# Gated cross-attention on one core: the queues of the attention stage in another order, the last key tile first, and the Newton step on VectorE

## The chip, the cores and the metric

The kernel runs on one core of a Trainium2 chip. The metric is device time in microseconds (us), the median of several executions. PE stands for TensorE, DVE for VectorE, ACT for ScalarE, POOL for GpSimd and SP for SyncE, here the queue that issues the attention stage's DMAs.

## The reference

For each of 16 batches, 112 rows of x (512 wide) attend to 359 context rows, and in a second softmax to 16 further ones (DCA), over 16 heads of 32. Queries and both kinds of keys are layer-normed inside each head. The result is added to x through a gate; a gated choice between two feed-forward experts follows.

```python
q = _ln((x @ Wq + bq).reshape(b, s1, H, HD), qn_w, qn_b)      # x is layer-normed by row before
kv = jnp.concatenate([y_main @ Wk + bk, y_main @ Wv + bv], axis=-1)
k = _ln(kv[..., :HD], kn_w, kn_b)                             # kv reshaped to heads
v = kv[..., HD:]
ctx = _attn(qT, k, v) + _attn(qT, k_dca, v_dca)               # softmax(q k / sqrt(32)) v, each by itself
x = x + tanh(g_xattn) * (ctx @ Wo + bo)
x = x + tanh(g_ffn) * where(top_expert == 0, expert0(_layernorm(x)), expert1(_layernorm(x)))
```

`_ln` divides by the root of a variance over the 32 elements of a head.

## The kernel before

The program has three stages: `prepare` (weights split in high and low parts, the DCA keys and values), `attend`, and `experts`. Only `attend` is changed.

`attend` is a software pipeline over batches. Each engine runs the same function `body(st)` for steps b = -2 to 16; steps 1 to 12 stand in a loop of two steps a turn (`run_steps`). In step b the parts are: `c`, the attention of batch b; `a`, the rest of the projections and norms of batch n = b+1; `e`, the first projections of batch m = b+2; `d`, the output projection of batch b-1. The order of the calls in `body` is the order on that engine's queue; semaphores join the queues. Nothing else orders the work.

A context has three key tiles, K0 and K1 of 128 rows and K2 of 112, with value tiles V0 to V2; Q is the query tile. The chain of one K or Q tile runs over five queues:

1. PE `project` (six matmuls of 512 columns, high and low parts) into one of three PSUM banks `work0` to `work2`; `BANK_OF` says which use takes which bank. A use waits (`wait_free`) until the bank's user before it has been read.
2. DVE `add_bias` reads the bank into t_kb and frees it; ACT `square`; DVE `head_var` (a sum over each head, and -(v + eps)/2 into t_ve, 16 columns); ACT `guess` (ln, then exp, 16 columns: a first value y of 1/sqrt(v)).
3. POOL `affine`: a Newton step on y (four instructions of 16 columns, written to t_newton and t_r), then three of 512 columns into t_ka: times t_r, times the norm's weight, plus its bias.
4. ACT `high` copies t_ka twice into a stack in f16; POOL `low` writes the rest of t_ka beside it.
5. SP `turn` issues a DMA transpose of the stack into kT or qT.

There is one t_ka and one stack for the K tiles, so each K tile's chain waits for the one before. PE takes the batch's first scores (`tops`) only when all four transposes have landed.

In `attend`, the work on batch b has four groups g of four heads. PE: `tops` (scores in rows of queries, for a maximum of segments), DVE `maxima` (reads them, L707) and `shifts`; PE `turn_shift` (the uses mt0 to mt3 of a bank) and ACT `shift_rows` (back into qT); PE `scores` in three key tiles; ACT `exps` (L880); PE `weigh` (probabilities times values, L1100, into `pv_acc`); DVE `context` (three instructions, L723, L724, L728). The two PSUM banks of `tops` are reused after `maxima`, and `weigh` of a group waits for `context` of the one before. In this text a step is cut into quarters A to D, one to each `scores(st, g, (0, 1))` on PE:

```python
project(st, "V0"); project(st, "V1")                        # A, before the change
turn_rows(st, "cT", ctxn...)                                # A: transposes the context of batch b-1
project(st, "K2"); project(st, "V2")                        # A
pe.wait_ge(s["y_lo_ready"], m + 1); project(st, "K0")       # B: y_lo is the context's low part, by POOL (context_low)
tops(n, npar, 0, 0, 2)                                      # end of C: waits for the transposes of all four tiles
```

Of the kernel before, what the change touches and what calls it, by code (L numbers as in the profile page):

```python
# [24 lines left out]
P = 128  # L25
# [11 lines left out]
W = 3 * P  # L37
# [11 lines left out]
BANK_OF = {"V0": 0, "V1": 1, "cT": 2, "K2": 0, "V2": 1, "mt1": 1,  # L49
# [8 lines left out]
VECTOR_OWN, SCALAR_OWN, POOL_OWN = 30, 10, 40  # L58
# [453 lines left out]
def attend(nc, a, w, rows, norms, kdT, vd_dram, gates, identf, identh, x1_dram, raw, first_in, wg, mask, before):  # L512
    with ExitStack() as ctx:
# [6 lines left out]
        def bank(name):  # L520
# [15 lines left out]
        lnv, newton, offset = (sb(f"t_{n}", [P, H]) for n in ("lnv", "newton", "offset"))  # L536
# [29 lines left out]
                 "var_ready", "rsqrt_ready", "scaled", "affine_ready",  # L566
# [21 lines left out]
        with nc.Block() as block:  # L588
# [64 lines left out]
            def _(dve):  # L653
# [47 lines left out]

                def maxima(b, g, lo, up):
# [35 lines left out]
                def body(st):  # L738
# [23 lines left out]
                    if st.a:  # L762
                        head_var(n, "K2")
# [33 lines left out]
                    if st.e:  # L797
                        row_rstd(m)
                        add_bias(st, m, "Q")
# [19 lines left out]
            def _(act):  # L819
# [55 lines left out]
                def exps(b, g):  # L875
                    at_least(act, s["pv_ready"], b * NG + (g - 1))
                    for k in range(3):
# [18 lines left out]
                def body(st):  # L896
                    n, npar, m = st.b + 1, 1 - st.parity, st.b + 2

                    if st.c:
                        exps(st.b, 0)  # L900
# [7 lines left out]
                    if st.a:  # L908
                        values(st, "V2")
                    if st.e:  # L910
                        row_center(m, st.parity)
# [4 lines left out]
                    if st.a:  # L916
                        square(st, n, "K2")

                    if st.c:
                        exps(st.b, 1)  # L920
                    if st.a:
                        high(n, "K1")
                        guess(n, "K2")
# [7 lines left out]
                    if st.c:  # L931
                        exps(st.b, 2)
                    if st.a:
                        high(n, "K2")
                    if st.e:
# [6 lines left out]
                    if st.c:  # L942
                        exps(st.b, 3)
                    if st.e:
                        high(m, "K0")
                        guess(m, "Q")
                    if st.a:
                        shift_rows(st, "mt0", 0)
                    if st.e:
                        square(st, m, "K1")  # L950

# [3 lines left out]
            def _(pool):  # L955
# [4 lines left out]
                def affine(batch, tile):  # L960
# [34 lines left out]
                def body(st):  # L995
                    n, npar, m = st.b + 1, 1 - st.parity, st.b + 2

                    if st.a:
                        low(n, "Q")

                        ng.tensor_copy(kT[npar][:, :, MAIN:W],
                                       kdT[:, :, one(n, DCA)]).then_inc(s["kd_copied"], 1)
                        affine(n, "K1")

                    if st.a:
                        low(n, "K1")
# [5 lines left out]
                    if st.a:  # L1012
                        low(n, "K2")
                    if st.e:
                        affine(m, "K0")
                    if st.a:
# [5 lines left out]

                    if st.e:
# [629 lines left out]
```

## Time and profile before

| what | value |
|---|---|
| median of 3 runs | 933.91 us (931.33 to 934.06) |
| the profiled execution, its own time | 933.53 us |
| its span | 931.6 us |
| PE busy in the span | 777.9 us (84%) |
| DVE, ACT, POOL busy | 61%, 44%, 53% |
| attention, first scores of step 1 to those of step 14 | 147.68 to 624.61 us |

The span is what the profile covers; the time of the same execution is 1.9 us longer. Busy time is a share of the whole span, and says little of a stage in which queues wait for each other; that is read from the timelines of the engines.

### The profile page before, as it was taken

Reading aid. Unit: us, or ns where it says so; the run is one execution under the profiler, and the core shown is the slowest. Engines: PE = TensorE matmul, PEld = TensorE weight load, DVE = VectorE, ACT = ScalarE, POOL = GpSimd, SP = SyncE. Lnnn points to the kernel's source line nnn. Section 1 sums busy time; section 2 is a strip of 40 time slices with the busy share of each in tenths; the row PEclk is TensorE's granted clock in tenths of the full one; section 3 lists DMA queues with packets and bytes.
Section 4 is the critical chain, followed back from the end, with each engine's and each line's share of the span. In section 5 each row is a group of like instructions: output and inputs, shape, how many; then the busy total and the mean of one; then the engine's idle time right before and its main releaser. Section 6 shows DMA issues by size and latency. Waiting matters only on the chain. (4 is left out here: it accounts for less than half of the span.)

```text
span 931.6 us, 15916 instructions
## 1 busy us (share of the span) xinstructions
PE 777.9 (84%) x4808; PEld 605.0 (65%) x4808; DVE 564.9 (61%) x1242; ACT 413.7 (44%) x835; POOL 497.0 (53%) x701
## 2 busy tenths in 40 slices
PE   3343779899899899899999998997964699999997
PEld 2132457677677677677776767776654487888885
DVE  6942446666766566566657665665626855655652
ACT  3233456465555565564554555654323322222221
POOL 1437866767777667767676777675013212333210
PEclk9766799999999999999998999999955699999999
DMA  8242323334334243333343342423007201111100
GB/s 240 90 127 57 84 55 73 84 66 102 78 68 101 52 94 81 70 74 84 62 101 78 68 100 53 92 59 73 12 21 249 90 12 40 41 40 41 34 23 34
DMA packets 149815, 69.95 MB, mean 75 GB/s; under 512 B 133678, under 2 KB 137774, under 8 KB 149776
## 3 DMA queue, kind: packets, MB, share of 16 engines
q1 hardware_dynamic: 147376, 62.11, 28.5%
q0 software_dynamic: 2400, 7.34, 2.3%
q8 instruction: 22, 0.36, 0.2%
q14 instruction: 17, 0.14, 0.0%
HBM read 29.82 MB, written 8.68 MB: 41 GB/s over the span
## 5 line engine op out<-in xcount | busy, mean ns | idle before, releaser
L707 DVE TENSOR_REDUCE peak<-top 112x24 f32<-112x384 f32 x256 | 130.8, 551 | 143.1 <-PE top L1069 142.8
L880 ACT ACTIVATE p<-score 128x448 f32<-128x448 f32 x192 | 97.6, 543 | 112.6 <-PE score L1086 111.3
L986 POOL TENSOR_TENSOR stack_k<-t_ka,stack_k 128x512 f16<-128x512 f32 (+1 forms) x48 | 55.9, 1165 | 109.7 <-ACT stack_k L849 109.7
L1100 PE MATMUL pv_acc<-v_last,p 128*112 128x66 f32 x512 | 101.8, 281 | 1.5 <-ACT p L880 0.6
L1100 PE MATMUL pv_acc<-v_mid,p 119*112 119x33 f32 x512 | 93.5, 265 | 0.0
L1069 PE MATMUL top<-kT,qT 128*112 128x384 f16 x256 | 73.2, 363 | 23.8 <-DMA kT<-stack_k 21.8
L1333 POOL DMA_INDIRECT out<-x_tile,index x15 | 16.0, 1065 | 132.0 <-DVE x_tile L1414 132.0
L1100 PE MATMUL pv_acc<-v_first,p 128*112 128x33 f32 x512 | 85.8, 250 | 0.0
L1553 PE MATMUL hidden<-up_split,xt_hi 128*128 (+1 forms) x240 | 79.2, 412 | 5.9 <-DVE down_split L1356 4.3
L1100 PEld LDWEIGHTS pv_acc<-v_last,p 128*112 128x112 f32 x512 | 71.4, 179 | 14.3 <-issue 13.5
L1569 PE MATMUL result<-down_split,h_hi 128*128 (+1 forms) x240 | 76.6, 400 | 1.1 <-DVE h_lo L1407 1.1
L1046 PE MATMUL work<-wk_hi,y_hi 128*128 128x512 f32 (+1 forms) x96 | 49.1, 512 | 32.6 <-issue 22.8
L1100 PEld LDWEIGHTS pv_acc<-v_mid,p 119*112 119x112 f32 x512 | 71.9, 180 | 0.0
L1100 PEld LDWEIGHTS pv_acc<-v_first,p 128*112 128x112 f32 x512 | 71.6, 180 | 0.0
L1086 PE MATMUL score<-qT,kT 128*128 128x112 f16 x768 | 65.2, 226 | 7.0 <-ACT p L880 2.4
L971 POOL TENSOR_TENSOR t_ka<-t_kb,t_r 128x512 f32<-128x512 f32 x64 | 67.2, 1049 | 5.0
L871 ACT ACTIVATE qT<-work 8x448 f16<-8x448 f32 x64 | 34.4, 537 | 79.3 <-PE work L1076 78.5
L1086 PEld LDWEIGHTS score<-qT,kT 128*128 128x128 f16 x768 | 51.0, 109 | 28.4 <-ACT p L880 23.4
L975 POOL TENSOR_TENSOR t_ka<-t_ka,row_kn_w 128x512 f32<-128x512 f32 (+1 forms) x48 | 61.0, 1270 | 3.8
L977 POOL TENSOR_TENSOR t_ka<-t_ka,row_kn_b 128x512 f32<-128x512 f32 (+1 forms) x48 | 60.9, 1269 | 3.8
L1069 PEld LDWEIGHTS top<-kT,qT 128*112 128x112 f16 x256 | 30.4, 139 | 40.4 <-issue 24.8
L1553 PEld LDWEIGHTS hidden<-up_split,xt_hi 128*128 128x128 f32 x240 | 45.7, 196 | 16.6 <-issue 6.7
(243 smaller groups left out, 1913.6 us busy)
## 6 DMA issues: line engine op xcount, KB each, us to landing
y_raw<-in_ctxT SPq DMA_DIRECT2D x16, 375.0 KB, 3.4
x_raw<-in_x SPq DMA_DIRECT2D x16, 224.0 KB, 2.9
x_scratch<-x SPq DMA_DIRECT2D x16, 224.0 KB, 3.2
w_raw<-in_W0aT SPq DMA_DIRECT2D x3, 512.0 KB, 6.9
w_more<-in_W0bT SPq DMA_DIRECT2D x3, 512.0 KB, 6.5
vd_scratch<-vd SPq DMA_DIRECT2D x1, 1056.0 KB, 5.9
v_last<-vd_scratch SPq DMA_DIRECT2D x16, 66.0 KB, 2.1
raw_wo<-in_Wo SPq DMA_DIRECT2D x1, 1024.0 KB, 9.1
```

The source lines that it names most:

```text
L707: nv.tensor_reduce(peak[:, g % 2, 0:W // SEG, h], top[h % 2][0:T, 0:W].rearrange("t (s k) -> t s k", k=SEG), AX.X, ALU.max)\
L880: ns.activation(p[g % 2][k][:, :], score[(3 * g + k) % 2][:, 0:G * T], ACT.Exp, scale=SCALE).then_inc(s["exp_ready"], 1)
L971: ng.tensor_tensor(heads(ka[0:m, :]), heads(kbs[k][0:m, :]), r.unsqueeze(2).to_broadcast([m, H, HD]), ALU.mult)\
L975: link(ng.tensor_tensor(heads(ka[0:m, :]), heads(ka[0:m, :]), norms[kind + "_w"][0:m, :].unsqueeze(1).to_broadcast([m, H, HD]), ALU.mult))
L977: ng.tensor_tensor(heads(ka[0:m, :]), heads(ka[0:m, :]), norms[kind + "_b"][0:m, :].unsqueeze(1).to_broadcast([m, H, HD]), ALU.add)\
L986: ng.tensor_tensor(stacks[tile][0:m, :, at:at + HD], heads(ka[0:m, :]), stacks[tile][0:m, :, 0:HD], ALU.subtract).then_inc(s["low_ready"], 1)
L1046: last = nt.matmul(dst, left[i][:, k, cols[0]:cols[0] + m], right[j][:, k, :], start=n == 0, stop=n == len(parts) - 1)
L1069: nt.matmul(top[h % 2][0:T, 0:W], qT[par][:, G * g + h, :], kT[par][:, G * g + h, :], start=True, stop=True).then_inc(s["top_ready"], 1)
L1086: last = nt.matmul(score[(3 * g + k) % 2][:, h * T:(h + 1) * T], kT[st.parity][:, G * g + h, one(k, P)], qT[st.parity][:, G * g + h, :], s ...
L1100: last = nt.matmul(pv[0:T, h * VW:h * VW + width], p[g % 2][k][0:USED[k], cols], v[st.parity][0:USED[k], G * g + h, :], start=k == 2, stop ...
L1553: last = nt.matmul(hidden[j][:, :], (x_hi, x_lo)[x][:, k, :], pick(ups, e, y, k * F + j * HALF, HALF), start=m == 0, stop=m == len(parts) - 1)
L1569: last = nt.matmul(result[:, :], (h_hi, h_lo)[x][:, f, :], pick(downs, e, y, f * C, C), start=m == 0, stop=m == len(parts) - 1)
```

## The change

The numbers of lines in the profile of before are those of the printed functions. Four things are changed.

- `affine` loses its Newton step on POOL (four instructions a tile). A new function `root` on DVE does it in three, and `affine` waits for its semaphore `rooted`.
- K2 is projected first in quarter A, ahead of V0, and its chain moves ahead on every engine; the banks are dealt anew: K2, V1, mt1, xT, Q on bank 0; V0, V2, K0, K1 on bank 1.
- K1's `head_var` and `guess` move from the start of a step to the end of the step before. On ACT `high` and `exps` are interleaved anew; POOL's `context_low` comes ahead of K1's `low` instead of behind it, the copy of the DCA keys behind `affine` of K2.
- On PE the output projection, Q and K1 are cut in two halves, with the third score tile between them.

```diff
-BANK_OF = {"V0": 0, "V1": 1, "cT": 2, "K2": 0, "V2": 1, "mt1": 1,
+BANK_OF = {"K2": 0, "V0": 1, "cT": 2, "V1": 0, "V2": 1, "mt1": 0,
...
+                def root(batch, tile):
...
+                    m, n, k = size_of(tile), place(batch, tile), CHAIN.index(tile) % 2
+                    v, y, r = ves[k][0:m, :], ys[k][0:m, :], rs[k][0:m, :]
+                    dve.wait_ge(s["rsqrt_ready"], n + 1)
+                    link(nv.tensor_tensor(r, y, y, ALU.mult))
+                    link(nv.tensor_tensor(r, r, v, ALU.mult))
+                    nv.scalar_tensor_tensor(out=r, in0=r, scalar=1.5, in1=y, op0=ALU.add, op1=ALU.mult)\
+                        .then_inc(s["rooted"], 1)
...
                     if st.c:
                         maxima(st.b, 1, 2, 4)
                     if st.a:
-                        head_var(n, "K1")
+                        root(n, "K1")
+                        add_bias(st, n, "K2")
                     if st.c:
                         shifts(st.b, 1)
                     if st.e:
                         row_stats(m, st.parity)
+                    if st.a:
+                        head_var(n, "K2")
                     if st.d:
                         low_rows(st, "cT", c_lo, c_hi, s["c_hi_ready"], st.b)
                     if st.a:
-                        add_bias(st, n, "K2")
+                        root(n, "K2")
...
                     if st.e:
+                        root(m, "K0")
                         row_rstd(m)
                         add_bias(st, m, "Q")
...
                     if st.e:
+                        root(m, "Q")
+                    if st.e:
                         add_bias(st, m, "K1")
                     if st.a:
                         maxima(n, 1, 0, 2)
+                    if st.e:
+                        head_var(m, "K1")
...
                     if st.a:
                         high(n, "Q")
+                    if st.c:
+                        exps(st.b, 0, (2,))
+                    if st.a:
+                        square(st, n, "K2")
                         values(st, "V0")
-                        guess(n, "K1")
-                        values(st, "V1")
                     if st.d:
                         high_rows(st, "cT", c_hi, s["c_hi_ready"])
                     if st.a:
+                        guess(n, "K2")
+                        values(st, "V1")
...
-                    if st.c:
-                        exps(st.b, 2)
                     if st.a:
                         high(n, "K2")
+                    if st.c:
+                        exps(st.b, 2, (0, 1, 2))
...
-                    v, y, r = ves[k][0:m, :], ys[k][0:m, :], rs[k][0:m, :]
-                    pool.wait_ge(s["rsqrt_ready"], n + 1)
-                    link(ng.tensor_tensor(newton[0:m, :], y, y, ALU.mult))
-                    link(ng.tensor_tensor(newton[0:m, :], newton[0:m, :], v, ALU.mult))
-                    link(ng.tensor_tensor(newton[0:m, :], newton[0:m, :], offset[0:m, :], ALU.add))
-                    link(ng.tensor_tensor(r, newton[0:m, :], y, ALU.mult))
+                    r = rs[k][0:m, :]
+                    pool.wait_ge(s["rooted"], n + 1)
...
                     if st.a:
                         low(n, "Q")
-
+                        affine(n, "K1")
+                    if st.e:
+                        context_low(m, st.parity)
+                    if st.a:
+                        low(n, "K1")
+                        affine(n, "K2")
...
                         tops(st.b, st.parity, 1, 2, 4)
+                    if st.a:
+                        project(st, "K2")
                     if st.c:
                         scores(st, 0, (2,))
                     if st.a:
                         project(st, "V0")
-                        project(st, "V1")
                     if st.d:
                         pe.wait_ge(s["ctx_ready"], st.b * NG)
                         turn_rows(st, "cT", ctxn[:, :, :].rearrange("t h d -> t (h d)"))
                     if st.a:
-                        project(st, "K2")
+                        project(st, "V1")
                         project(st, "V2")
```

On PE, quarter A of the loop's first step, from the second matmul of `tops` on, before (wk and wv are the weights of keys and values; rows of 112 partitions are K2's, those of 128 here V0's):

```order
L1069 MATMUL top<-kT,qT 112x384
L89 REGISTER_ALU
L1086 MATMUL score<-qT,kT 128x112 x4
L89 ISA
L1046 MATMUL work<-wv_hi,y_hi 128x512
L1046 MATMUL work<-wv_lo,y_hi 128x512
L1046 MATMUL work<-wv_hi,y_lo 128x512
L1046 MATMUL work<-wv_hi,y_hi 128x512
L1046 MATMUL work<-wv_lo,y_hi 128x512
L1046 MATMUL work<-wv_hi,y_lo 128x512
```

and now:

```order
L1103 MATMUL top<-kT,qT 112x384
L89 ISA
L1059 MATMUL work<-wk_hi,y_hi 112x512
L1059 MATMUL work<-wk_lo,y_hi 112x512
L1059 MATMUL work<-wk_hi,y_lo 112x512
L1059 MATMUL work<-wk_hi,y_hi 112x512
L1059 MATMUL work<-wk_lo,y_hi 112x512
L1059 MATMUL work<-wk_hi,y_lo 112x512
L89 REGISTER_ALU
L1120 MATMUL score<-qT,kT 128x112 x4
L89 ISA
L1059 MATMUL work<-wv_hi,y_hi 128x512
```

K2's six matmuls stand ahead of the third score tile, where V0 stood behind it.

On DVE, quarter A of the same step, from the last `maxima` of group 1 on, before:

```order
L707 TENSOR_REDUCE peak<-top 112x24
L706 REGISTER_ALU
L707 TENSOR_REDUCE peak<-top 112x24
L89 ISA
L696 REGISTER_ALU
L697 TENSOR_REDUCE t_r<-t_sq 128x16
L145 REGISTER_ALU
L698 TENSOR_SCALAR t_ve<-t_r 128x16
L714 TENSOR_REDUCE peak<-peak 112x4
L666 ISA
```

and now:

```order
L717 TENSOR_REDUCE peak<-top 112x24
L716 REGISTER_ALU
L717 TENSOR_REDUCE peak<-top 112x24
L706 ISA
L707 TENSOR_TENSOR t_r<-t_y 128x16
L145 REGISTER_ALU
L708 TENSOR_TENSOR t_r<-t_r,t_ve 128x16
L145 REGISTER_ALU
L709 SCALAR_TENSOR_TENSOR t_r<-t_r,t_y 128x16
L89 REGISTER_ALU
L576 ISA
L689 TENSOR_TENSOR t_kb<-work,row_bk 112x512
```

The variance of K1 (two rows on t_r and t_ve) is gone from here; the three rows of `root` for K1 (L707 to L709 of the new file) and the bias of K2 stand between the maxima and the shift.

On POOL, the start of a step from behind `low` of Q, before:

```order
L986 TENSOR_TENSOR stack_q<-t_ka,stack_q 112x16x32
L1001 ISA
L1001 COPY kT<-kdT 128x16x16
L965 REGISTER_ALU
L966 TENSOR_TENSOR t_newton<-t_y 128x16
L145 ISA
L967 TENSOR_TENSOR t_newton<-t_newton,t_ve 128x16
L145 REGISTER_ALU
L968 TENSOR_TENSOR t_newton<-t_newton,t_offset 128x16
L145 REGISTER_ALU
L969 TENSOR_TENSOR t_r<-t_newton,t_y 128x16
```

and now:

```order
L1007 TENSOR_TENSOR stack_q<-t_ka,stack_q 112x16x32
L990 REGISTER_ALU
L992 TENSOR_TENSOR t_ka<-t_kb,t_r 128x512
L996 TENSOR_TENSOR t_ka<-t_ka,row_kn_w 128x512
L145 ISA
L998 TENSOR_TENSOR t_ka<-t_ka,row_kn_b 128x512
L1012 REGISTER_ALU
L1013 TENSOR_TENSOR y_lo<-y_raw,y_hi 128x750
L1007 TENSOR_TENSOR stack_k<-t_ka,stack_k 128x16x32
L990 REGISTER_ALU
```

The copy and the four Newton rows are gone ahead of the three wide rows of `affine` (L992, L996, L998 of the new file), and y_lo stands ahead of stack_k.

## Rows read from the trace of the kernel before

**Rows 1.** Windows: a whole step, a slow stretch; per engine busy us, then PEclk.

```profile
403.51:440.37 36.86, 33.91 (x238) 26.24 (x238) 23.49 (x59) 20.59 (x45) 26.81 (x36) 0.95 0.36 78
...
433.50:437.10 3.60, 3.51 (x13) 2.55 (x13) 3.30 (x10) 2.75 (x7) 2.08 (x2) 0.53 0.37 107
```

**Rows 2.** Timeline, TensorE, one step: start, length, idle before and its releaser.

```profile
403.51 0.56 PE L1086 MATMUL score<-qT,kT 128*128 128x112 f16 x8
...
404.70 0.48 PE L1046 MATMUL work<-wv_hi,y_hi 128*128 128x512 f32 x1
...
407.56 0.55 PE L1054 MATMUL work<-identf,ctxn 112*128 112x112 f32 x4
...
411.67 0.36 PE L1076 MATMUL work<-identf,peak 112*8 112x112 f32 x2 [0.36 <-ACT v_last L888]
...
414.34 0.56 PE L1086 MATMUL score<-qT,kT 128*128 128x112 f16 x8
...
418.37 0.55 PE L1054 MATMUL work<-identf,xn 112*128 112x112 f32 x4
...
420.10 0.47 PE L1046 MATMUL work<-wk_hi,y_hi 128*128 128x512 f32 x1 [1.19 <-issue]
...
424.65 0.56 PE L1086 MATMUL score<-qT,kT 128*128 128x112 f16 x8
...
428.80 0.36 PE L1076 MATMUL work<-identf,peak 112*8 112x112 f32 x2
...
432.61 0.53 PE L1069 MATMUL top<-kT,qT 128*112 128x384 f16 x2 [0.97 <-DMA kT<-stack_k]
...
440.37 0.56 PE L1086 MATMUL score<-qT,kT 128*128 128x112 f16 x8
```

**Rows 3.** Timeline, TensorE: first tops of all; first scores of steps 0, 1, 14, 15.

```profile
103.16 0.86 PE L1069 MATMUL top<-kT,qT 128*112 128x384 f16 x2 [4.91 <-DMA kT<-stack_k]
...
109.68 0.57 PE L1086 MATMUL score<-qT,kT 128*128 128x112 f16 x8 [0.63 <-ACT qT L871]
...
147.68 0.56 PE L1086 MATMUL score<-qT,kT 128*128 128x112 f16 x8
...
624.61 0.56 PE L1086 MATMUL score<-qT,kT 128*128 128x112 f16 x8
...
657.83 0.56 PE L1086 MATMUL score<-qT,kT 128*128 128x112 f16 x8
```

**Rows 4.** Timeline, GpSimd: an affine (first Newton, first and last wide row); one at 441.20.

```profile
408.67 0.22 POOL L966 TENSOR_TENSOR t_newton<-t_y 128x16 f32<-128x16 f32 x1
...
409.87 1.05 POOL L971 TENSOR_TENSOR t_ka<-t_kb,t_r 128x512 f32<-128x512 f32 x1
...
412.35 1.27 POOL L977 TENSOR_TENSOR t_ka<-t_ka,row_kn_b 128x512 f32<-128x512 f32 x1
...
441.20 1.27 POOL L977 TENSOR_TENSOR t_ka<-t_ka,row_qn_b 112x512 f32<-112x512 f32 x1
```

**Rows 5.** DMA issues: line, queue, count, us from issue to landing.

```profile
kT<-stack_k SPq DMA_TRANSPOSE x48, 4.3
```

**Rows 6.** Timeline, VectorE, end of that step and start of the next.

```profile
435.17 0.68 DVE L697 TENSOR_REDUCE t_r<-t_sq 112x16 f32<-112x512 f32 x1
...
437.49 0.69 DVE L689 TENSOR_TENSOR t_kb<-work,row_bk 128x512 f32<-128x512 f32 x1
...
438.09 1.01 DVE L707 TENSOR_REDUCE peak<-top 112x24 f32<-112x384 f32 x2
...
440.57 0.21 DVE L723 RECIPROCAL inv<-pv_acc 112x8 f32<-112x8 f32 x1 [1.47 <-PE pv_acc L1100]
```

**Rows 7.** Timeline, VectorE: instructions with two SBUF operands.

```profile
41.89 0.17 DVE L367 TENSOR_TENSOR r<-r,y 128x16 f32<-128x16 f32 x1
...
416.74 0.29 DVE L728 TENSOR_TENSOR ctxn<-ctx_parts 112x128 f32<-112x128 f32 x1
...
441.27 1.35 DVE L728 TENSOR_TENSOR ctxn<-ctx_parts 112x128 f32<-112x128 f32 x1
```

More of the change, by code:

```diff
@@ L873, in shift_rows, with exps @@
                                   ACT.Copy, scale=-1.0 / UNIT).then_inc(w_free[st.bank(use)], 1)
-                def exps(b, g):
+                def exps(b, g, tiles):
                     at_least(act, s["pv_ready"], b * NG + (g - 1))
-                    for k in range(3):
+                    for k in tiles:
                         n = b * (3 * NG) + (3 * g + k)
@@ L915, in body @@
                         shift_rows(st, "mt1", 1)
-                    if st.a:
-                        square(st, n, "K2")
                     if st.c:
-                        exps(st.b, 1)
+                        exps(st.b, 1, (0, 1))
                     if st.a:
                         high(n, "K1")
-                        guess(n, "K2")
+                    if st.c:
+                        exps(st.b, 1, (2,))
                     if st.e:
@@ L942, in body @@
                     if st.c:
-                        exps(st.b, 3)
+                        exps(st.b, 3, (0, 1))
                     if st.e:
                         high(m, "K0")
+                    if st.c:
+                        exps(st.b, 3, (2,))
+                    if st.e:
                         guess(m, "Q")
@@ L950, in body @@
                         square(st, m, "K1")
+                        guess(m, "K1")
                 run_steps(act, body, chain)
@@ L1023, in body @@
                     if st.e:
+                        affine(m, "K0")
                         low(m, "K0")
@@ L1040, in _, with three @@
                 nt = nc.tensor
-                def three(dst, m, left, right, depth, cols):
+                def three(dst, m, left, right, depth, cols, half=None):
                     parts = [(k, i, j) for k in range(depth) for i, j in ((0, 0), (0, 1), (1, 0))]
+                    mid = len(parts) // 2
                     for n, (k, i, j) in enumerate(parts):
+                        if half is not None and (n >= mid) != (half == 1):
+                            continue
                         last = nt.matmul(dst, left[i][:, k, cols[0]:cols[0] + m], right[j][:, k, :],
@@ L1056, in turn_rows, with project, queries, mix @@
                     last.then_inc(w_ready[st.bank(use)], 1)
-                def project(st, tile):
+                def project(st, tile, half=None):
                     k = int(tile[1])
-                    wait_free(pe, st, tile)
-                    three(work[st.bank(tile)][0:ROWS[k], :], ROWS[k], (y_hi, y_lo), w["w" + tile[0].lower()], KK,
-                          (FIRST_KEY[k],)).then_inc(w_ready[st.bank(tile)], 1)
+                    if half != 1:
+                        wait_free(pe, st, tile)
+                    last = three(work[st.bank(tile)][0:ROWS[k], :], ROWS[k], (y_hi, y_lo), w["w" + tile[0].lower()],
+                                 KK, (FIRST_KEY[k],), half)
+                    if half != 0:
+                        last.then_inc(w_ready[st.bank(tile)], 1)
+                def queries(st, half):
+                    if half == 0:
+                        assert st.bank("Q") == st.bank("xT")
+                        wait_free(pe, st, "Q")
+                        pe.wait_ge(s["x_hi_ready"], st.b + 3)
+                    last = three(work[st.bank("Q")][0:T, :], T, (x_hi, x_lo), w["wq"], KC, (0,), half)
+                    if half == 1:
+                        last.then_inc(w_ready[st.bank("Q")], 1)
+                def mix(st, half):
+                    if half == 0:
+                        assert st.bank("Wo") == st.bank("cT")
+                        wait_free(pe, st, "Wo")
+                        pe.wait_ge(s["c_hi_ready"], st.b)
+                    last = three(work[st.bank("Wo")][0:T, :], T, (c_hi, c_lo), w["wo"], KC, (0,), half)
+                    if half == 1:
+                        last.then_inc(w_ready[st.bank("Wo")], 1)
                 def tops(b, par, g, lo, up):
@@ L1129, in body @@
                         tops(st.b, st.parity, 2, 2, 4)
+                    if st.d:
+                        mix(st, 0)
+                    if st.c:
                         scores(st, 1, (2,))
                     if st.d:
-                        wait_free(pe, st, "Wo")
-                        pe.wait_ge(s["c_hi_ready"], st.b)
-                        assert st.bank("Wo") == st.bank("cT")
-                        three(work[st.bank("Wo")][0:T, :], T, (c_hi, c_lo), w["wo"], KC, (0,))\
-                            .then_inc(w_ready[st.bank("Wo")], 1)
+                        mix(st, 1)
                     if st.e:
@@ L1152, in body @@
                         tops(st.b, st.parity, 3, 2, 4)
+                    if st.e:
+                        queries(st, 0)
+                    if st.c:
                         scores(st, 2, (2,))
                     if st.e:
-                        assert st.bank("Q") == st.bank("xT")
-                        wait_free(pe, st, "Q")
-                        pe.wait_ge(s["x_hi_ready"], m + 1)
-                        three(work[st.bank("Q")][0:T, :], T, (x_hi, x_lo), w["wq"], KC, (0,))\
-                            .then_inc(w_ready[st.bank("Q")], 1)
+                        queries(st, 1)
                     if st.c:
```

29 lines of the change are left out of this document (11 added, 18 removed).

## The prediction

> **What bounds the kernel now.** I read the windows of one step first, then TensorE's timeline of that step, then the starts of all steps. The step from 403.51 to 440.37 us lasts 36.86 us; TensorE is busy 33.9 us of it, VectorE 23.5, GpSimd 26.8, ScalarE 20.6 [rows 1]. The reader is to see that TensorE is nearly always busy, and that its own work is still less than the step. From the starts in the timeline [rows 2]:
>
> - Quarter A runs 403.51 to 414.34. Mt1's turn waits about 0.43 us (the row says 0.36) for ScalarE to read V2 out of the bank. Without it 10.40.
> - Quarter B runs to 424.65. The transposes of x end about 0.39 us after 418.37 (the like group at 407.56 takes that), and K0 starts at 420.10, as its low context part y_lo comes late: 1.34 us. Without it 8.97.
> - Quarter C: 424.65 to 428.80, and then turn and weigh, 2.67 us (411.67 to 414.34), so to 431.47: 6.82. The first tops of the next batch start at 432.61, 1.14 us late, for the transpose of K2.
> - Quarter D runs 432.61 to 440.37, 7.76 us. The same instructions take elsewhere 0.42 (two tops; I take it from their distance to the next work, under the 0.53 of their row) + 1.19 (scores and tops, 403.51 to 404.70) + 1.43 (half of 404.70 to 407.56, two projections) + 0.42 + 2.67 = 6.13. The other 1.63 us are clock: from 433.50 to 437.10 the granted clock is 0.53, about the lower level of 1.2 GHz, after the wait for K2's transpose [rows 1].
>
> Bare work is thus 32.32 us a step and the four losses 4.54. Steps 1 to 13 take 624.61 - 147.68 = 476.93, 36.69 each [rows 3]. So the attention stage is bound by TensorE's order with a chain (K2's norm, by VectorE, ScalarE, GpSimd and a DMA) that ends 1.1 us too late once a step.
>
> **The change, part by part.** I walk one step, 0 being the first scores of quarter A. Bare starts on TensorE are now: K2 at 1.0, V0 2.65, the context's transposes 4.1, V1 4.5, V2 5.9, mt1 7.8, B at 10.4, K0 14.9, C at 19.4, Q ends 23.5, the next batch's tops 26.2, D's scores 26.6, the end 32.3. The number of matmuls stays; halving a product moves them only.
>
> *K2 early, Newton off GpSimd.* An affine on GpSimd took 1.20 (408.67 to 409.87) + 3.75 (to 412.35 + 1.27) [rows 4]. The first part goes; 4.8 us a step leave GpSimd. K1's affine can start behind Q's low part, at about 4.8, and ends at 8.5. ScalarE gets to the high part of the context at about 9.4 and GpSimd's y_lo (1.8 us, between two tiles) ends at about 12.0, against 14.9 to 15.9 when K0 wants it: the 1.34 us go, with 3 us to spare. K1's high part goes behind two exps of quarter B, at 12.7; low to 14.5; K2's affine to 18.4; its high part goes ahead of the exps of quarter C (about 19.6), low ends at 21.3, and the transpose, 4.3 us to landing [rows 5], is there at 25.7. Tops want it at 26.2, or later if A or D is later: the 1.14 us go, with 0.5 to 1.5 us to spare, and with them what follows, the 1.63 us at the lower clock. Mt1's bank is now freed by V1, at about 8.3 in the case below, when mt1 is due at 8.8: 0.43 us go.
>
> *VectorE gets the roots.* One such instruction takes 0.17 us, 0.2 with the gap [rows 7]: 0.6 a root, 2.5 a step, on an engine that is idle 13.4 of 36.9 us [rows 1]. But they stand in its busiest stretch. Tops at 26.2 let the first maxima start 0.4 later; four maxima with their pauses end at 28.5. From the variance of Q to the end of the next maxima VectorE had no pause before, 435.17 to 438.09 + 1.01, 3.9 us [rows 6]; + 0.6 (root of Q) is 33.0. Weigh of D waits for the context in there, about 0.1, and tops' second pair for maxima about 0.25, so the next step starts at 32.7. Then variance of K1 0.8 (0.68 and a short one), 33.8; context 0.7 (440.57 to 441.27) and its last instruction; two maxima 0.93; root of K1 0.6; bias of K2 0.6 (437.49 to 438.09) [rows 6]. The bias frees bank 0, and V1, which now follows K2 on that bank, waits for it. V1 is due at 32.7 + 4.5 = 37.2; the sum without any collision is 33.8 + 1.0 + 0.93 + 0.6 + 0.6 = 36.9, just in time.
>
> *Collisions.* The last instruction of context takes 0.29 alone, and 1.35 at 441.27; it ends at 442.62, just after GpSimd's row of 441.20 + 1.27 = 442.47 [rows 4, 7]. So an instruction with two SBUF operands waits for the GpSimd instruction that runs. Root's instructions are of that kind too. Affine of Q starts behind its root at 31.4 and ends at 35.2: context's last instruction waits until then, 0.7. Root of K1 meets Q's low part (1.2 long) in its middle, 0.6. Only once: GpSimd's next work waits for this very root. Bounds for this root's wait are 0 and 1.2, and I take the middle. K2's root meets K1's affine, but has 4 us of cover; those of K0 and Q run while GpSimd waits for them, 0. V1 is then free at 38.2 instead of 37.2: **1.0 us a step lost**, in which TensorE idles as it did for y_lo, a wait after which the clock stayed up (TensorE ran B at its bare pace behind it).
>
> The Trainium skill (SBUF — State Buffer, section Who interferes with whom) states that a VectorE instruction with two SBUF inputs and a GpSimd instruction that reads SBUF exclude each other for the whole instruction, whichever was first. By that rule, the rows at 441 agree, and the change moves 12 instructions a step into its reach; VectorE's sum would be by the rule what it is above.
>
> Step after: 32.32 + 0.35 + 1.0 = 33.7, against 36.69: 3.0 us by 13 steps = 39. At the ends I estimate, less surely: filling, where the first tops waited 4.91 us for a transpose [rows 3], gains 6 (three roots of 1.2 off GpSimd's chain less 0.6 on VectorE, y_lo 1.8 into a gap, one ScalarE copy no longer ahead of Q's guess); step 0, 38.0 us now (109.68 to 147.68), about 33.8, 4.2; step 14, 33.2 now, 2.7; the last steps and the experts nothing. Together 39 + 12.9 = 52. The profiled execution took 933.53, span 931.6; 933.5 - 52 = 881.5. The median of the runs shown is 933.91, 0.4 above it. I say 881.
>
> **Rivals.**
>
> - *Main, collisions cost 0.4 to 1.6 us a step:* 33.1 to 34.3 a step, gain 31 to 47 and 10 to 15 at the ends, 871 to 893. Chance 0.48.
> - *No late V1.* If VectorE is a little earlier than I walk it, the step is 32.7: 4.0 by 13 = 52, and 14: 867; with ends better by 4, 863. For it: my sum without collisions is in time. Against it: the collision at 441 is in the trace and its cause stays. 0.22.
> - *The clock falls anyway.* The lower clock came behind a wait of 1.0 us that itself followed the narrow matmuls of weigh; the wait at y_lo had none. If the new wait for V1, or one at D, brings it back, 1.6 us return each step: 21 in all, 902. 0.20.
> - *The gain isn't there.* K2's high part on ScalarE now stands ahead of the exps of C; if K2's affine is late by 3 us, weigh of C waits, and the chain is as long as it was: within 0.3%. The slack of 0.5 to 1.5 us at the transpose speaks for some of it, GpSimd's 4.8 us fewer against. 0.03; and half-way, 903 to 930, 0.03.
> - *Slower: VectorE becomes the bound.* Its idle time is 36.69 - 23.5 = 13.2 a step, less 2.5 for the roots 10.7. If each of the 12 instructions waited for a GpSimd instruction, it would have to be over 10.7 / 12 = 0.89 us each to lengthen the step. At a whole one, 1.27, it is 15.2 - 10.7 = 4.5 a step, 58, less 13 at the ends: 979. Against it: two of four roots run while GpSimd waits for them. Weaker forms end below it. 0.04.
>
> **How the numbers follow.** The likeliest case gives 881. Main and no late V1 hold 0.70; with the fallen clock 0.90. The range 863 to 904 leaves out what is beyond these, and about 0.1 for sizes I have wrong inside them. 0.3% of 934 us, 2.8 us, is about what measurement tells from no change. Faster by more than that 0.93, within it 0.03, slower 0.04.
>
> **What would show it.** In the profile after: steps of about 33.7 us; TensorE without idle time ahead of K0 and of the next batch's first tops, and with about 1 us ahead of the values' matmuls behind the context's transposes, released by VectorE's t_kb; mt1 without a wait; PEclk 1.00 in most steps; context's last instruction and the first of K1's root stretched to 0.7 to 1.3 us, the other two at 0.17. The prediction is wrong if PEclk still falls once a step, if the first tops still wait for a DMA, or if the roots of K0 and Q are stretched as well.

## The result

| | before | changed |
|---|---|---|
| median | 933.98 us (931.33 to 934.75, 4 runs) | 892.46 us (890.92 to 895.03, 4 runs) |
| span of the profiled execution | 931.6 us | 891.1 us |
| a step, mean of 12 | 36.66 us | 34.17 us |

The ratio is 0.9563, 95% interval 0.9533 to 0.9593: 4.4% faster, 41 us. A step is here and below the distance between two transposes of the context on TensorE (the use cT), from step 1 to step 13, read in one trace.

The page after, its span and its head; busy us, share, and count of instructions for each engine:

```profile
span 891.1 us, 15786 instructions
...
PE 762.7 (86%) x4808; PEld 595.1 (67%) x4808; DVE 635.9 (71%) x1434; ACT 411.9 (46%) x835; POOL 441.3 (50%) x444
```

GpSimd lost 257 instructions and VectorE gained 192; VectorE's busy time rose by 71 us, where 192 instructions of 0.17 us make 33. The windows of two steps after, which answer to the first of [rows 1] (length, then PE, PEld, DVE, ACT, POOL busy, PEclk):

```profile
407.91:442.50 34.59, 32.35 (x238) 25.00 (x238) 28.43 (x72) 20.49 (x45) 22.85 (x20) 1.00 0.39 83
442.50:475.95 33.45, 32.05 (x238) 24.93 (x238) 27.80 (x72) 20.49 (x45) 22.85 (x20) 1.00 0.41 86
```

The granted clock is 1.00 in both. Two lengths alternate: the first step of a turn of the loop takes about 34.5, the second 33.5. Step 1 alone is longer, 36.3, at a granted clock of 0.95. TensorE's timeline of the longer one, which answers to [rows 2]:

```profile
407.91 0.56 PE L1120 MATMUL score<-qT,kT 128*128 128x112 f16 x8
...
411.80 0.55 PE L1067 MATMUL work<-identf,ctxn 112*128 112x112 f32 x4
...
413.30 0.51 PE L1059 MATMUL work<-wv_hi,y_hi 128*128 128x512 f32 x1 [0.95 <-DVE t_kb L689]
...
417.45 0.36 PE L1110 MATMUL work<-identf,peak 112*8 112x112 f32 x2 [0.76 <-ACT v_mid L904]
...
420.23 0.56 PE L1120 MATMUL score<-qT,kT 128*128 128x112 f16 x8
...
428.87 0.56 PE L1120 MATMUL score<-qT,kT 128*128 128x112 f16 x8
...
435.69 0.51 PE L1103 MATMUL top<-kT,qT 128*112 128x384 f16 x2
...
440.15 0.38 PE L1134 MATMUL pv_acc<-v_last,p 128*112 128x66 f32 x2 [0.31 <-DVE ctx_parts L734]
...
442.50 0.56 PE L1120 MATMUL score<-qT,kT 128*128 128x112 f16 x8
```

The waits for y_lo and for K2's transpose are gone. In their place V1 waits 0.95 us for K2's bias, mt1 waits 0.76 us for a value tile, and weigh of D 0.31 us. The starts that answer to [rows 3]:

```profile
97.07 0.86 PE L1103 MATMUL top<-kT,qT 128*112 128x384 f16 x2 [7.07 <-DMA kT<-stack_k]
102.90 0.57 PE L1120 MATMUL score<-qT,kT 128*128 128x112 f16 x8 [0.63 <-ACT qT L887]
...
134.02 0.56 PE L1120 MATMUL score<-qT,kT 128*128 128x112 f16 x8
...
577.82 0.56 PE L1120 MATMUL score<-qT,kT 128*128 128x112 f16 x8
...
611.36 0.94 PE L1120 MATMUL score<-qT,kT 128*128 128x112 f16 x8
```

Up to step 0 the new kernel is 6.8 us ahead, step 0 gives 6.9 (38.0 to 31.1), steps 1 to 13 give 33.1 (476.9 to 443.8), step 14 takes 0.3 more, and what follows 6.0 more (273.8 to 279.7): 40.5 in all, the difference of the spans.

VectorE and GpSimd at the start of the longer step, and VectorE in the shorter one; these answer to [rows 4, 6, 7]:

```profile
411.09 0.16 DVE L707 TENSOR_TENSOR t_r<-t_y 128x16 f32<-128x16 f32 x1
411.29 1.03 DVE L708 TENSOR_TENSOR t_r<-t_r,t_ve 128x16 f32<-128x16 f32 x1
412.36 0.18 DVE L709 SCALAR_TENSOR_TENSOR t_r<-t_r,t_y 128x16 f32<-128x16 f32 x1
412.56 0.69 DVE L689 TENSOR_TENSOR t_kb<-work,row_bk 112x512 f32<-112x512 f32 x1
...
415.17 1.25 DVE L698 TENSOR_SCALAR t_ve<-t_r 112x16 f32<-112x16 f32 x1
...
445.68 0.95 DVE L707 TENSOR_TENSOR t_r<-t_y 128x16 f32<-128x16 f32 x1
...
449.59 0.17 DVE L698 TENSOR_SCALAR t_ve<-t_r 112x16 f32<-112x16 f32 x1
```

```profile
411.10 1.19 POOL L1007 TENSOR_TENSOR stack_q<-t_ka,stack_q 112x512 f16<-112x512 f32 x1 [1.01 <-ACT stack_q L865]
...
415.11 1.28 POOL L998 TENSOR_TENSOR t_ka<-t_ka,row_kn_b 128x512 f32<-128x512 f32 x1
```

K1's root begins just ahead of Q's low part. Its second instruction meets it and ends at 412.32, just behind 411.10 + 1.19 = 412.29; only then can K2's bias start, at 412.56. The variance of K2 ends at 416.42, just behind 415.11 + 1.28 = 416.39; in the shorter step it takes 0.17. The roots of K0 and Q take 0.16 to 0.18 an instruction in both steps.

### The profile page after: what moved, and what is told of

The parts are those of the page before. It is cut to its first block and busy times, and to the rows that moved or that the text cites. A ratio compares the mean times of both kernels' runs of the same rounds, so it can differ in the third digit from the quotient of the medians.

```text
span 891.1 us, 15786 instructions
## 1 busy us (share of the span) xinstructions
PE 762.7 (86%) x4808; PEld 595.1 (67%) x4808; DVE 635.9 (71%) x1434; ACT 411.9 (46%) x835; POOL 441.3 (50%) x444
## 5 line engine op out<-in xcount | busy, mean ns | idle before, releaser
L1134 PE MATMUL pv_acc<-v_mid,p 119*112 119x33 f32 x512 | 95.8, 270 | 0.0
L992 POOL TENSOR_TENSOR t_ka<-t_kb,t_r 128x512 f32<-128x512 f32 x64 | 67.1, 1048 | 54.4 <-DVE t_r L709 51.2
L1134 PE MATMUL pv_acc<-v_first,p 128*112 128x33 f32 x512 | 87.9, 255 | 0.0
L1134 PEld LDWEIGHTS pv_acc<-v_last,p 128*112 128x112 f32 x512 | 73.5, 184 | 19.2 <-issue 17.7
L845 ACT ACTIVATE t_sq<-t_kb 128x512 f32<-128x512 f32 x64 | 40.4, 631 | 83.0 <-DVE t_kb L689 64.3
L1134 PEld LDWEIGHTS pv_acc<-v_mid,p 119*112 119x112 f32 x512 | 74.4, 186 | 0.0
L1134 PEld LDWEIGHTS pv_acc<-v_first,p 128*112 128x112 f32 x512 | 74.0, 186 | 0.0
L998 POOL TENSOR_TENSOR t_ka<-t_ka,row_kn_b 128x512 f32<-128x512 f32 (+1 forms) x48 | 65.5, 1364 | 3.8
L1120 PE MATMUL score<-qT,kT 128*128 128x112 f16 x768 | 61.9, 219 | 3.2 <-ACT p L896 2.5
L1120 PEld LDWEIGHTS score<-qT,kT 128*128 128x128 f16 x768 | 47.1, 105 | 24.7 <-ACT p L896 13.1
L996 POOL TENSOR_TENSOR t_ka<-t_ka,row_kn_w 128x512 f32<-128x512 f32 (+1 forms) x48 | 61.6, 1284 | 3.8
L1059 PE MATMUL work<-wv_hi,y_hi 128*128 128x512 f32 (+1 forms) x96 | 41.4, 431 | 17.9 <-DVE t_kb L689 17.9
L887 ACT ACTIVATE qT<-work 8x448 f16<-8x448 f32 x64 | 34.4, 537 | 40.9 <-PE work L1110 40.5
```

The lines of the kernel that those rows point to most:

```text
L992: ng.tensor_tensor(heads(ka[0:m, :]), heads(kbs[k][0:m, :]), r.unsqueeze(2).to_broadcast([m, H, HD]), ALU.mult)\
L996: link(ng.tensor_tensor(heads(ka[0:m, :]), heads(ka[0:m, :]), norms[kind + "_w"][0:m, :].unsqueeze(1).to_broadcast([m, H, HD]), ALU.mult))
L998: ng.tensor_tensor(heads(ka[0:m, :]), heads(ka[0:m, :]), norms[kind + "_b"][0:m, :].unsqueeze(1).to_broadcast([m, H, HD]), ALU.add)\
L1059: last = nt.matmul(dst, left[i][:, k, cols[0]:cols[0] + m], right[j][:, k, :], start=n == 0, stop=n == len(parts) - 1)
L1120: last = nt.matmul(score[(3 * g + k) % 2][:, h * T:(h + 1) * T], kT[st.parity][:, G * g + h, one(k, P)], qT[st.parity][:, G * g + h, :], s ...
L1134: last = nt.matmul(pv[0:T, h * VW:h * VW + width], p[g % 2][k][0:USED[k], cols], v[st.parity][0:USED[k], G * g + h, :], start=k == 2, stop ...
```

## Experiments

The first series asks which part of the change pays. Theory: the order (K2 and y_lo early). Rival: the Newton step off GpSimd.

**e1: the new order, the Newton step left on GpSimd.**

```diff
-                        root(n, "K1")                       # and the other three calls of root
...
+                    pool.wait_ge(s["rsqrt_ready"], n + 1)
+                    link(ng.tensor_tensor(newton[0:m, :], y, y, ALU.mult))
+                    link(ng.tensor_tensor(newton[0:m, :], newton[0:m, :], v, ALU.mult))
+                    link(ng.tensor_tensor(newton[0:m, :], newton[0:m, :], offset[0:m, :], ALU.add))
+                    link(ng.tensor_tensor(r, newton[0:m, :], y, ALU.mult))
```

> The changed kernel's order on every queue, but the Newton step back on GpSimd as four instructions. Theory (the gain is the order's: K2 early, y_lo early): most of the gain stays, and VectorE, without the roots of Q and K1 and the 0.7 us that K1's root is held up, frees K2's bank about 1.9 us earlier, so TensorE's wait of 0.9 us ahead of V1 goes; the GpSimd chain is longer by 1.2 less 0.6 us a tile, and K2's transpose, which lands just in time in the changed kernel, may be late by up to 1 us. 885 to 905 us. Rival (moving the Newton step is what pays): 915 to 934 us, with the first tops waiting for K2's transpose again in each step.

Measured: 866.65 us, ratio to before 0.9288 (0.9236 to 0.9341), a step 32.35 us. TensorE's waits from 200 to 550 us (in total, times, longest), and the windows row of the same stretch:

```profile
PE pv_acc L1124 <- DVE ctx_parts L724: 2.3, 10, 0.3
```

```profile
200.00:550.00 350.00, 345.05 (x2561) 269.55 (x2559) 272.18 (x641) 222.51 (x490) 286.98 (x383) 1.00 0.41 88
```

That is below the whole range that I had written. The wait ahead of V1 is gone, as expected, mt1's too, and K2's transpose is not late. The new order without the move gives 67 us; moving the Newton step takes 26 of them back.

**e2: the kernel before, only the Newton step on VectorE.** The four Newton rows of affine are replaced by the wait for rooted, and root is called for K1 behind the row statistics, for K2 ahead of K0's bias, for K0 ahead of row_rstd, for Q ahead of K1's bias.

```diff
+                    if st.a:
+                        root(n, "K1")
                     if st.d:
                         low_rows(st, "cT", c_lo, c_hi, s["c_hi_ready"], st.b)
```

> The kernel before with only the Newton step moved to VectorE, as three instructions, each root placed just ahead of where its affine wants it. Theory of the order: K2's transpose lands at most 1 us earlier (two roots of its chain, 1.2 on GpSimd against 0.6 on VectorE), the wait for y_lo shrinks by at most what GpSimd saves before it, and VectorE's instructions are held up by GpSimd's. 915 to 935 us. Rival (the Newton step is what pays): 900 or less.

Measured: 934.28 us, ratio 1.0005 (0.9974 to 1.0037), a step 36.44. TensorE's waits from 200 to 550 us, and one of GpSimd's:

```profile
PE work L1058 <- issue: 10.5, 9, 1.2
PE top L1081 <- DMA kT<-stack_k: 10.1, 10, 1.0
PE work L1088 <- ACT v_last L904: 3.3, 9, 0.4
POOL t_ka L983 <- DVE t_r L709: 42.1, 38, 2.1
```

The same three waits of TensorE as before, of the same lengths. What GpSimd saves goes into a wait for the roots, 1.1 us each in the mean. In the old order, with the roots at these places, the move gives nothing; other places were not tried. With e1, in which the gain comes without the move, the rival is wrong.

**e3: the kernel before, only y_lo earlier.**

```diff
                         affine(n, "K1")
-                    if st.a:
-                        low(n, "K1")
                     if st.e:
                         context_low(m, st.parity)
+                    if st.a:
+                        low(n, "K1")
```

> The kernel before with one call moved: GpSimd's low part of the context ahead of K1's low part. The wait ahead of K0 on TensorE, 1.19 us in each step, should go, as GpSimd idles over 3 us there for K1's high part. If the terms of my sum add, the time falls by 1.3 us in each of 13 steps, 17 us, to about 917 us. Rival: the step is set by K2's chain and its DMA, which does not move, so that TensorE only waits longer for that transpose, and the time stays within 5 us of 934.

Measured: 921.42 us, ratio 0.9837 (0.9788 to 0.9885), a step 35.94. The wait ahead of K0 is gone, and the one for K2's transpose stays as it was:

```profile
PE top L1068 <- DMA kT<-stack_k: 10.0, 10, 1.1
PE work L1075 <- ACT v_last L888: 3.7, 10, 0.4
PE top L1068 <- DVE peak L707: 1.5, 8, 0.2
```

A step shrinks by 0.72 us where I reckoned 1.3. Quarter B gives the 1.3 (from 10.3 to 8.9 us in most steps), and quarter C takes most of the rest back (from 8.0 to 8.5): its second pair of tops now waits for VectorE's maxima. From C's first scores to its projection of Q pass 1.81 us (415.92 to 417.73) in this run and 1.20 (424.65 to 425.85) before; the list above shows only a part of it. y_lo's place is thus worth 13 us of the 67. The other 54 belong to the rest of the order: K2's place, the banks, K1's variance, the exps and the halves. They were not taken apart one by one; e5 and e10 test two of them.

The second series asks what VectorE's part costs, and why. Theory: an instruction of VectorE that meets one of GpSimd waits for its end. Rival: VectorE is late by its own work.

**e6: the same roots, with one SBUF operand each** (Newton step left out).

```diff
-                    link(nv.tensor_tensor(r, y, y, ALU.mult))
-                    link(nv.tensor_tensor(r, r, v, ALU.mult))
-                    nv.scalar_tensor_tensor(out=r, in0=r, scalar=1.5, in1=y, op0=ALU.add, op1=ALU.mult)\
+                    link(nv.tensor_reduce(r, y.unsqueeze(2), AX.X, ALU.add))
+                    link(nv.tensor_reduce(r, y.unsqueeze(2), AX.X, ALU.add))
+                    nv.tensor_reduce(r, y.unsqueeze(2), AX.X, ALU.add)\
```

> The changed kernel with the three instructions of each root replaced by three reductions of one element each, with one operand in SBUF (a copy of y; the Newton step is left out). Same places, same waits, same count; only the second SBUF operand is gone. Theory of the collision: none of them is stretched (0.2 us each, where now 7 in 10 of K1's roots hold one of 0.9 to 1.0 us), the wait ahead of V1 falls from 0.9 to about 0.2 us, and the time to about 883. Rival (VectorE is simply late by its own work): the wait stays at 0.9 and the time at 892.

Measured: 876.44 us, ratio to before 0.9367 (0.9322 to 0.9412), a step 32.97. The groups of the root in the changed kernel from 200 to 550 us (busy us, mean ns), and behind them the same groups in e6:

```profile
L707 DVE TENSOR_TENSOR t_r<-t_y 112x16 f32<-112x16 f32 (+1 forms) x42 | 14.1, 335 | 0.0
L708 DVE TENSOR_TENSOR t_r<-t_r,t_ve 112x16 f32<-112x16 f32 (+1 forms) x42 | 11.6, 277 | 1.4
```

```profile
L708 DVE TENSOR_REDUCE t_r<-t_y 128x16 f32<-128x16 f32 (+1 forms) x42 | 7.1, 170 | 1.4
L707 DVE TENSOR_REDUCE t_r<-t_y 128x16 f32<-128x16 f32 (+1 forms) x42 | 6.7, 160 | 0.0
```

TensorE's waits in that stretch of e6; the one ahead of V1 is not among them:

```profile
PE pv_acc L1134 <- DVE ctx_parts L734: 3.1, 10, 0.3
PE work L1110 <- ACT v_mid L904: 0.9, 5, 0.2
```

With as many instructions in the same places, 16 us come back, and the wait ahead of V1 is gone. In the changed kernel it was 10.1 us in 11 times. So of the 1.82 us that a step loses against e1, 1.20 are collisions of the roots and 0.62 their presence. (About 0.15 of the 1.20 is the lower clock of step 1 in the changed kernel's trace.) The Trainium skill (SBUF — State Buffer, section Who interferes with whom) says that an instruction with two SBUF inputs contends with GpSimd's reads, and that a reduction never contends; this pair of runs agrees, 335 ns against 160.

**e7: the sum goes straight to ScalarE.** VectorE's tensor_scalar behind each variance is dropped; the Newton step leaves out eps.

```diff
-                    link(nv.tensor_reduce(r[0:m, :], heads(sq[0:m, :]), AX.X, ALU.add))
-                    nv.tensor_scalar(ves[CHAIN.index(tile) % 2][0:m, :], r[0:m, :], -0.5 / HD, -0.5 * EPS_HEAD,
-                                     ALU.mult, ALU.add)\
+                    nv.tensor_reduce(ves[CHAIN.index(tile) % 2][0:m, :], heads(sq[0:m, :]), AX.X, ALU.add)\
...
-                    link(nv.tensor_tensor(r, r, v, ALU.mult))
+                    link(nv.scalar_tensor_tensor(out=r, in0=r, scalar=-0.5 / HD, in1=v, op0=ALU.mult, op1=ALU.mult))
...
-                    link(ns.activation(lnv[0:m, :], ves[k][0:m, :], ACT.Ln, scale=-2.0))
+                    link(ns.activation(lnv[0:m, :], ves[k][0:m, :], ACT.Ln, scale=1.0 / HD, bias=eps[0:m, :]))
```

> The changed kernel, but VectorE's tensor_scalar behind each variance (16 columns, mean 0.44 us and up to 1.27 in the changed kernel, 0.17 at best) is gone: ScalarE's ln takes the sum itself with scale and bias, and the factor goes into the root's second instruction. Theory: in every second step that instruction, for K2, is held up 1.1 us by a GpSimd instruction, and through K2's guess and V1's copy makes mt1 wait 0.8 us; that wait goes, and K2's and K1's chains are 0.2 to 1 us shorter: 1 us in every second step, 6 to 12 us in all, 880 to 886. Rival: the wait at mt1 is the turn of the loop, and stays: 892.

Measured: 871.47 us, ratio 0.9331 (0.9269 to 0.9394), a step 33.05. TensorE's only wait from 200 to 550 us:

```profile
PE work L1058 <- DVE t_kb L690: 9.4, 11, 1.0
```

The wait at mt1 is gone in every step, so it was not the turn of the loop. A step gains 1.12 us, more than the 0.4 us a step that the wait was worth: quarter A is 0.63 us shorter in the mean, and D 0.39, where the context's wait went too. The last two distances take 27.6 and 24.8 us, 8.8 less than in the changed kernel; the first of them ran at a granted clock of 1.00 in this trace, where the changed kernel had 0.84. So some 9 of the 25 us between the two profiled executions lie at the end, where the clock differs from one execution to the next (see e9).

**e4: K2's bias ahead of K1's root.**

```diff
-                        root(n, "K1")
                         add_bias(st, n, "K2")
+                        root(n, "K1")
```

> The changed kernel with one swap on VectorE: K2's bias ahead of K1's root. The root (0.6 us) and the GpSimd instruction it waits for (0.7 us) no longer stand before the bank is freed; Q's low part is over by the time of the root. Theory (VectorE's queue ahead of that bias, with its two collisions, makes the wait ahead of V1): the wait of 0.9 us goes or shrinks below 0.2, 0.7 to 1.0 us a step less, 880 to 885 us. Rival (K1's affine, which now starts 0.6 us later, sets the step through K2's transpose, which lands just in time): no gain, 890 to 895 us.

Measured: 891.46 us, ratio to before 0.9546 (0.9495 to 0.9597), not told apart from the changed kernel; a step 34.10. TensorE's waits from 200 to 550 us, and the windows row of that stretch:

```profile
PE work L1110 <- ACT v_mid L904: 6.6, 9, 0.9
PE pv_acc L1134 <- DVE ctx_parts L734: 3.3, 11, 0.3
PE work L1110 <- DVE peak L724: 1.7, 3, 0.6
```

```profile
200.00:550.00 350.00, 336.26 (x2409) 262.99 (x2409) 287.34 (x732) 210.21 (x464) 235.37 (x196) 0.97 0.41 85
```

The wait ahead of V1 is gone, as the theory has it, and the time is the rival's, but not by the rival's cause: no transpose is waited for. The wait moved on to mt1, where the collision of the variance now bites in nearly every step. But that is not why the time stays. Nine of the steps 1 to 13 run at a granted clock of 1.00; eight of them take 33.2 to 33.5 us and the mean of the nine is 33.2, where such steps of the changed kernel have a mean of 34.0. The other four take 38.4, 35.5, 36.6 and 34.3, at 0.87, 0.95, 0.91 and 0.95, some 12 us more than four at 33.2. It is not one execution's: the mean granted clock was 0.909 to 0.917 in all four executions of e4, and 0.922 to 0.930 in the four of the changed kernel. So the swap takes 0.8 us off a step, and a lower clock takes the gain back; what in this order brings it on stays open.

**e8: e4 and e7 together.** The edits are those two.

> The two changes of bias first and of the sum straight to ScalarE together. If both waits are as I read them, they add: about 34.0 us a step becomes 32.7, 17 us in all, about 875. If K2's transpose sets the step as soon as V1 no longer does, 882 or more, with TensorE waiting for a DMA ahead of the first tops.

Measured: 855.40 us (853.83 to 858.68), ratio to before 0.9130 (0.9085 to 0.9174), a step 32.15. TensorE has no wait that the profile lists between 200 and 550 us, and is busy 347 of 350:

```profile
200.00:550.00 350.00, 347.18 (x2580) 272.37 (x2578) 295.64 (x733) 226.07 (x489) 248.55 (x208) 1.00 0.36 87
```

It is the fastest version here, 80 us or 8.7% below before and 37 us below the changed kernel, where e4 gave 1 and e7 21. In steps at a clock of 1.00 the gains nearly add: 0.8 us for e4, 0.9 for e7, 1.8 for both. The sum of 1 and 21 falls short of 37 mostly because e4's trace has four of the steps 1 to 13 at a lower clock, some 12 us, and e8's has none.

The third series asks what the other parts of the new order are for.

**e5: no halves.** As here for the output projection, also for Q and K1:

```diff
-                        mix(st, 0)
-                    if st.c:
                         scores(st, 1, (2,))
                     if st.d:
+                        mix(st, 0)
                         mix(st, 1)
```

> The changed kernel with the third score tile ahead of the output projection, of Q and of K1 again, instead of between their halves. Theory: the halves hide only the 0.17 us by which the third score tile waits for the first exp; in the kernel before, TensorE's quarters with 0.2 us there were already near the bare sum. Within 5 us of 892. Rival: exps come out earlier for the copies behind them on ScalarE, K2's high part comes later or sooner by this, and as K2's transpose is just in time the step moves by over 0.5 us.

Measured: 915.93 us, ratio to before 0.9795 (0.9739 to 0.9851), a step 35.71. A new wait stands in quarter C of each step, here the third score tile behind ScalarE's first exp, and TensorE's list from 200 to 550 has it nine times:

```profile
413.40 0.37 PE L1120 MATMUL score<-qT,kT 128*128 128x112 f16 x4 [1.05 <-ACT p L896]
```

```profile
PE score L1120 <- ACT p L896: 8.1, 9, 1.1
```

K2's high part now stands ahead of those exps on ScalarE, and half a product of Q is what TensorE does meanwhile. The halves are worth 1.5 us a step, 23 us: about 1 us is this wait. The rest lies in quarter B, which is 0.3 us longer at a clock of 1.00 and 1.3 more in every second step, at about 0.84. The theory in my expectation was wrong.

**e10: the exps ahead of K2's high part.**

```diff
-                    if st.a:
-                        high(n, "K2")
                     if st.c:
                         exps(st.b, 2, (0, 1, 2))
+                    if st.a:
+                        high(n, "K2")
```

> The changed kernel with ScalarE's three exps of group 2 ahead of K2's high part again, instead of behind it. They cannot all run before the third score tile, 2.9 us after the quarter's start, so the high part comes 2 to 3 us later, and K2's transpose, which lands just in time in the changed kernel, is 2 to 3 us late. Theory (K2's chain has no slack, and its wait brings the lower clock back): a DMA wait of about 2 us ahead of the first tops and then 1.0 to 1.6 us of clock, 3 to 4 us a step: 925 to 945 us. Rival (there is slack): 890 to 900.

Measured: 936.28 us, ratio to before 0.9991 (0.9968 to 1.0014), a step 37.55. The whole gain is gone by one swap on ScalarE. The wait for K2's transpose is back, at 2.4 us, and the first tops behind it run at 0.88 us a pair, with 0.51 in the changed kernel:

```profile
429.87 0.88 PE L1103 MATMUL top<-kT,qT 128*112 128x384 f16 x2 [2.39 <-DMA kT<-stack_k]
```

```profile
200.00:550.00 350.00, 322.28 (x2181) 249.64 (x2180) 267.75 (x661) 188.03 (x416) 212.96 (x178) 0.90 0.37 78
```

**e9: the changed kernel once more**, for the clock in the last steps.

> The changed kernel once more, unchanged, for its trace. In the first trace TensorE ran at half clock for some 12 us in the last two steps of the attention stage, which made them 5.4 us longer than in the kernel before. If the change's order causes it, the same stretch shows again within 1 us; if it is chance, the last two steps differ by several us, and the time of this run by as much. The steps of the loop should repeat to 0.1 us.

Measured: 893.2 us in one run. The last two distances between transposes of the context, steps 14 to 16, are 30.35 and 26.68 here and were 31.43 and 29.72: 4.1 us less. But steps 1, 5 and 13 took 34.9, 36.9 and 35.4 (the last two at a granted clock of 0.95), where the first trace had one such, step 1 with 36.3. A window of the last steps in the first trace is this: TensorE never pauses, and has half the clock.

```profile
610.00:622.00 12.00, 12.00 (x68) 10.38 (x68) 4.92 (x12) 3.58 (x7) 0.00 (x0) 0.50 0.01 1
```

The first trace has half the clock from 600 to 606 us too, where e9 has 1.00; from 606 to 619 e9 has 0.50 as well. So a part of this is there in both executions, and another part moves. The end of the stage has a lowered clock in every kernel here: the last of these distances ran at 0.67 to 0.85 in all twelve traces, 0.83 in the one of before. What brings it on at a busy engine stays open.

## Why the prediction held, and where not

The quarters tell where the sum held. Means of nine steps (3 to 11), in us, each quarter from the first scores of its group, D from the first tops:

| | A | B | C | D | sum |
|---|---|---|---|---|---|
| before | 10.84 | 10.38 | 8.00 | 7.35 | 36.57 |
| bare work, forecast | 10.40 | 8.97 | 6.82 | 6.13 | 32.32 |
| e8, no listed wait | 10.28 | 8.66 | 6.79 | 6.42 | 32.15 |
| the change, forecast | 11.40 | 8.97 | 6.82 | 6.48 | 33.67 |
| the change, measured | 11.82 | 8.64 | 6.81 | 6.81 | 34.08 |

- **What bounds the kernel: right.** Bare work was put at 32.32 us a step; e8 takes 32.15. The parts agree less well than the sum: B was put 0.3 too high and D 0.3 too low, and that these cancel is luck. The clock's share in D was put too high as well, 1.63 us: in the trace of before, D takes 6.54 where it runs at a granted clock of 1.00, and 7.76 in the step that the prediction read, so 1.2.
- **y_lo and K2 early, with the clock behind them: right.** Both waits are gone and the clock is 1.00 in the loop from step 2 on. But the slack of K2's transpose, put at 0.5 to 1.5 us, holds only with K2's high part ahead of the exps; behind them it is 2.4 us short (e10). Step 0 gained 6.9, not 4.2, the filling 6.8, not 6.
- **V1's wait: right in size and cause.** 1.0 was forecast, 0.92 measured in the mean, with the context's instruction and one of K1's root stretched; e6 shows the root's part. Inside it the sizes differ: the root lost about 0.8 where 0.6 was put, the context's instruction 0.3 to 0.6 where its end was put 0.7 late. D was to lose 0.35 over its bare work, as 0.1 at weigh and 0.25 at the tops; against e8 it loses 0.39, and 0.31 of it is the wait at weigh. K2's root, forecast at 0.17, has an instruction of 0.65 in the shorter step, at 450.30, which costs nothing.
- **What failed: "0.43 us go" at mt1.** It came back as 0.76 us in every second step. I charged the collisions to two-operand instructions and passed over the variance's tensor_scalar, which has one; its 1.25 us at 415.17 and e7 show it. On ScalarE K2's guess waits for it, and behind the guess stands the copy of V1 that frees mt1's bank. The trace of before already held such rows: the 64 of that tensor_scalar had a median of 0.18 us and a longest of 0.96; after, 0.34 and 1.27. The Trainium skill (SBUF — State Buffer, section Who interferes with whom) says that tensor_scalar can enter a mode that takes the port pair shared with GpSimd; these rows agree with it.
- **What failed: "halving a product moves them only".** It is worth 1.5 us a step (e5), and the forecast had no term for it.
- **What failed: the end.** Step 14 was to gain 2.7 and the rest nothing; they lost 6.3. The trace has half the clock there from 600 to 606 and from 610 to 622 us; 4.1 us of the last two distances were back in e9, so most of the loss moves from one execution to the next.
- The sum was 52 us and is 41: the loop gave 33.1 instead of 39, the start 3.5 more, the end 9 less. The main case's own span, 871 to 893, holds 892.46 only just. No rival case happened as written; of the fallen clock one step of the loop shows some (step 1), and two in e9. The sum hid that one part of the change, the Newton step's move, is a loss by itself, which its terms (1.0 and part of 0.35 a step) said and I did not draw out: 26 us (e1).

## What to carry to other kernels

Before you move a small instruction from GpSimd to VectorE, look at what GpSimd runs at that moment: 0.17 us became 1.03 beside a GpSimd instruction of 1.19, and everything queued behind it moved too. Read what an edit does to a step from steps at the same granted clock: e4 looked worth 1 us and took 0.8 us off each step that ran at 1.00. A copy's place on ScalarE decided the whole gain: trace each chain to its last DMA, and test its slack by a swap.

## What the chip showed that I had not expected

- A tensor_scalar of 16 columns, one SBUF operand, took 1.25 us beside GpSimd's 1.28 us instruction and 0.17 at its shortest. The bias, one operand in PSUM and one in SBUF, stayed at 0.68 to 0.69 us in all 48 records of that trace, 46 of which lie beside a GpSimd instruction.
- TensorE had half the clock while it was busy all the time, from 610 to 622 us. A swap of two calls on VectorE's queue (e4) brought lower clocks into four steps of the loop, down to 0.87 over a step.
